# Attention stage: projection and feed-forward products made in pairs in the scores' tile shape, scores placed by key tile

### What is the reference?

```python
# x: (16, 2048, 1024) float32; 16 heads of 64; causal attention
x = x + 0.5 * ffn(layernorm(x))
x = x + attn(layernorm(x))
x = x + 0.5 * ffn(layernorm(x))
# attn: q, k, v = x @ W.T + b
#       softmax(q k^T / 8, causal) v, then @ Wp.T + bp
# ffn:  x @ W_shared.T + (two gate weights, normalised) * (x @ W_expert.T) + bias
```

### Which lines change?

Products are taken two at a time from the list. Such a pair is made by `halves`: in phase 0 the first product's upper 64 rows of the contraction and the second's lower 64 rows run beside each other, 8 matmuls each; in phase 1 the two are swapped. Both products begin together and end together. A cycle of the new order has two steps of attention and one such pair (or half of one, `cycle(True)`), or a single product beside it. The scores of one key tile are an entry of their own (`sc`), the values of two steps are made together at the end of a cycle, and the tile of exponentials has three buffers in place of two. `bc` is four matmuls of 32 columns into the first bank of the scores in place of one into bank 6 or 7. The last 22 products, not 26, are left behind attention.

```diff
-LAG = 2
+NPT = 3
 def valued(k):
-    if k >= NQUAD:
-        return [k - LAG]
-    m = k - START[QUADS[k][4]]
-    if m < 2:
-        return [k - LAG] if k >= LAG else []
-    return [] if m % 2 else [k - LAG, k - LAG + 1]
+    return [k - 2, k - 1] if k >= 2 else []
...
+    def cycle(half):
...
+        if is_diag(k - 2):
+            out.append(("mk", k - 2))
+        out.append(("sc", k - 1, 0))
+        now = split
+        if not now:
+            now = pair()
+            out.append(("half", now[0], now[2], 0, NDC))
+        out.append(("sc", k - 1, 1))
+        if k < NQUAD:
+            out.append(("sc", k, 0))
+        if is_diag(k - 1):
+            out.append(("mk", k - 1))
+        if split or not half:
+            out.append(("half", now[0], now[2], 1, NDC - 2))
+        if k < NQUAD:
+            out.append(("sc", k, 1))
+        if split or not half:
+            out.append(("half", now[0], now[2], 1, NDC))
+        spread()
+        out.append(("vl", k))
+        if split or not half:
+            x, between, y = now
...
+                out.extend([x, y] + follow(x) + follow(y) + between)
+        if is_end(k - 1):
+            out.append(("oe", ended))
...
+        k += 2
...
+        due = pace() + credit
+        if not pair() or due > 2.5 * NDC * MATMUL:
+            credit -= NDC * MATMUL
+            single()
+        elif due < 1.5 * NDC * MATMUL and k < NQUAD:
+            cycle(True)
+            credit = 0.0
+        else:
+            cycle(False)
+            credit = max(-0.0, due - 2 * NDC * MATMUL)
...
+            def halves(x, y, phase, upto):
+                start = done.get((x, phase), 0)
+                done[x, phase] = upto
+                done[x] = done[y] = DCN
+                if not phase and not start:
+                    begin(x)
+                    begin(y)
+                if phase and not start:
+                    e.wait_ge(p_half, HALVES[x])
+                upper, lower = (x, y) if not phase else (y, x)
+                for dc in range(start, upto):
+                    a, b = operands(upper, dc)
+                    m = e.matmul(sbank(upper), a[0:64], b[0:64], start=(phase == 0 and dc == 0),
+                                 stop=(phase == 1 and dc == DCN - 1))
+                    a, b = operands(lower, dc)
+                    n = e.matmul(sbank(lower), a[64:128], b[64:128], start=(phase == 0 and dc == 0),
+                                 stop=(phase == 1 and dc == DCN - 1))
+                if not phase:
+                    n.then_inc(p_half, 1)
+                elif upto == DCN:
+                    was_filled(m, y)
+                    was_filled(n, x)
...
                 elif kind == "bc":
-                    bank_free(en)
+                    e.wait_ge(a_ex, 2 * SPREAD_AT[u] + 1)
+                    if u:
+                        e.wait_ge(a_ln, u)
                     e.wait_ge(v_ds, u + 1)
-                    was_filled(e.matmul(sbank(en), SEL[:, 0 if u // HPN % 4 else 1, :], DSB[:, u % 2, :],
-                                        start=True, stop=True), en)
+                    for g in range(4):
+                        i = e.matmul(PS[32 * g:32 * g + 32, S_BANK, :],
+                                     SEL[:, 0 if u // HPN % 4 else 1, 32 * g:32 * g + 32], DSB[:, u % 2, :],
+                                     start=True, stop=True)
+                    i.then_inc(p_bc, 1)
```

More of the change, by code:

```diff
@@ L325, in tensor_work, with follow, feeds @@
-    return 240 + n + 120 * bool(v) + 0.62 * sum(sum(step_cols(q)) for q in v)
+    return 190 + 1.05 * sum(step_cols(k)) if k < NQUAD else 0
 MATMUL = 213
 NDC = 8
+def follow(e):
+    if e[0] == "f" and e[1] == 0 and e[2] >= 8:
+        return [("hs", 1, e[2], e[3])]
+    if e[0] == "p":
+        return [("hs", 2, e[1], e[2])]
+    return []
+def feeds(light, e):
+    if light[0] == "ol":
+        return e[0] == "p" and e[1] // 4 == light[1]
+    if light[0] != "t":
+        return False
+    if e[0] == "f":
+        return light[1] == 2 * e[1] and light[2] == e[2]
+    return e[0] in ("q", "k", "v") and light[1] == 1 and light[2] // 4 == (e[1] // 4 if e[0] == "v" else e[1])
@@ L332, in make_order @@
 def make_order():
     other = a_order() + c_order()
+    heavy = [e[0] in HEAVY for e in other]
+    first = other.index(("v", 3, 1))
+    last = len(other)
+    left = LEFT
+    while left:
+        last -= 1
+        left -= heavy[last]
+    total = sum(heavy[first + 1:last])
+    ready = [sum(heavy[first + 1:other.index(("v", 4 * i + 3, 1)) + 1]) + 6 for i in range(NCHUNK)]
     out = []
-    k = avail = before = loaded = 0
+    pos = k = avail = before = loaded = ended = p = hold = wait = pend = 0
@@ L338, in make_order @@
+    credit = 0.0
     stored = set()
+    ends, stores = [], []
+    split = None
     def loads():
         nonlocal loaded
-        while loaded < NUNIT and START[loaded + 1] <= avail and START[PRED[loaded] + 1] <= max(0, k - LAG):
+        while loaded < NUNIT and START[loaded + 1] <= avail and PRED[loaded] < ended:
             out.append(("al", loaded))
             loaded += 1
[L347 to L422, removed]
@@ L423, in make_order, with counted @@
+    def counted(e):
+        nonlocal p, hold, wait, avail, pend, before
+        p += 1
+        hold -= 1
+        wait -= 1
+        if wait == 0:
+            avail = pend
+            loads()
         for s in stores:
@@ L432, in make_order, with single, pair @@
             hold, before = wait + 4, START[HPN * (e[1] // 4)]
[L433 to L436, removed]
+    def single():
+        nonlocal pos
+        e = other[pos]
+        pos += 1
+        out.append(e)
+        out.extend(follow(e))
+        if pos > first:
+            counted(e)
+    def pair():
+        n = pos + 1
+        while n < last and not heavy[n]:
+            n += 1
+        if n >= last or any(feeds(t, other[n]) for t in other[pos + 1:n]):
+            return None
+        return other[pos], other[pos + 1:n], other[n]
@@ new lines, in free, with spread @@
+    def free():
+        return k == NQUAD or k < avail and (hold < 0 or k < before)
+    def spread():
+        while ends:
+            u = ends.pop(0)
+            out.append(("bc", u))
+            stores.append([u, 4])
+    def cycle(half):
+        nonlocal k, pos, split, ended
+        if is_diag(k - 2):
[20 more added lines that the diff above has]
+            x, between, y = now
+            pos += 2 + len(between)
+            if y[0] == "f" and any(t[0] == "gb" for t in between):
+                out.extend([x] + between + [y] + follow(x) + follow(y))
+            else:
+                out.extend([x, y] + follow(x) + follow(y) + between)
+        if is_end(k - 1):
+            out.append(("oe", ended))
+            ends.append(ended)
+            ended += 1
+        loads()
+        if split or not half:
+            counted(x)
+            counted(y)
+            split = None
+        else:
+            split = now
+        k += 2
@@ new lines, in pace @@
+    def pace():
+        slow = 0
+        for i in range(QUADS[min(k, NQUAD - 1)][4] // HPN, NCHUNK):
+            until = ready[i + 1] if i + 1 < NCHUNK else total
+            todo = range(k - 1, START[HPN * (i + 1)])
+            ahead = max(1, until - p) * NDC * MATMUL + sum(tensor_work(q) for q in todo)
+            slow = max(slow, ahead / max(1, sum(scalar_work(q) for q in todo)))
+        return slow * (scalar_work(k - 1) + scalar_work(k)) - tensor_work(k - 1) - tensor_work(k)
+    while pos < len(other):
+        e = other[pos]
+        if not heavy[pos]:
+            if e[0] == "ol":
+                while loaded_by(e[1]) not in stored:
+                    if ends:
+                        spread()
+                    u = stores.pop(0)[0]
+                    out.append(("os", u))
+                    stored.add(u)
+            out.append(e)
+            pos += 1
+            continue
+        if pos <= first or pos >= last or k > NQUAD:
+            single()
+            if pos >= last and ends:
+                spread()
+            continue
+        if k == 0 and free():
+            out.extend([("sc", 0, 0), ("sc", 0, 1)])
+            k = 2
+            single()
+            continue
+        if not free():
+            single()
+            continue
+        if split:
+            cycle(True)
+            credit = 0.0
+            continue
+        due = pace() + credit
+        if not pair() or due > 2.5 * NDC * MATMUL:
+            credit -= NDC * MATMUL
+            single()
+        elif due < 1.5 * NDC * MATMUL and k < NQUAD:
+            cycle(True)
+            credit = 0.0
+        else:
+            cycle(False)
+            credit = max(-0.0, due - 2 * NDC * MATMUL)
@@ L437, in make_order @@
+    assert k > NQUAD and not ends
+    for u, _ in stores:
+        out.append(("os", u))
     return out
+LEFT = 22
 ORDER = make_order()
@@ L456 @@
 for _e in ORDER:
[L457 to L459 removed]
+    if _e == ("sc", 0, 0):
```

(90 more changed lines are left out.)

66 lines of the change are left out of this document (38 added, 28 removed).

### Where does the old version spend its time?

One profiled execution on the slowest core, in us unless ns is written; L12 is line 12 of the kernel. 1 busy time (PEld: TensorE's weight loads), 2 busy tenths in 40 slices (PEclk: granted clock), 3 DMA queues, 4 the chain that ended last, 5 costly groups with the idle time before them and its releaser, 6 DMA issues.

```text
span 1230.6 us, 28817 instructions; the slowest of 8 cores (1218.8 to 1230.6 us)
## 1 busy us (share of the span) xinstructions
PE 1144.3 (93%) x9038; PEld 444.0 (36%) x9038; DVE 699.1 (57%) x1239; ACT 740.6 (60%) x937; POOL 533.1 (43%) x794
## 2 busy tenths in 40 slices
PE   4779988988999999999999999999999989999997
PEld 2334433333333333333333333333333333333343
DVE  6674777765556356445535654457555555455465
ACT  3352233556677677677667556576777757776711
POOL 5623654246146224504612626435718162625352
PEclk9799999999999999999999999999999989999999
DMA  9979657796366357537534655645665573637142
GB/s 281 327 247 295 174 145 165 197 240 143 110 159 187 104 154 199 139 111 186 158 105 117 176 125 181 179 125 149 187 190 133 193 225 110 208 97 239 29 153 86
DMA packets 206760, 206.93 MB, mean 168 GB/s; under 512 B 127251, under 2 KB 171795, under 8 KB 206614
## 3 DMA queue, kind: packets, MB, share of 16 engines
q1 hardware_dynamic: 198560, 200.85, 58.9%
q10 hardware_dynamic: 8054, 4.25, 1.2%
HBM read 117.23 MB, written 66.85 MB: 150 GB/s over the span
## 4 chain that ended last, share of the span: by engine, by line
PE 76%; DVE 9%; issue 6%; DMA 3%; ACT 2%; SPq 2%; POOL 1%; DVEq 0%; ACTq 0%; POOLq 0%
PE PS L1103 48%; PE PS L1022 11%; PE PS L1045 11%; PE PS L1053 5%; DVE BNS L1183 2%; PE PS L1167 1%; DMA ATT<-wte 1%; DVE VST L1265 1%; DMA XC<-x 1%; DVE PT L1290 1%; DVE QKS L1254 1%; DVE XC L1239 1%; ACT PT L1394 1%; SPq L954 1%; DVE XN L1212 1%
## 5 line engine op out<-in xcount | busy, mean ns | idle before, releaser
L1394 ACT ACTIVATE PT<-PS,MB 128x1024 bf16<-128x1024 f32 (+3 forms) x428 | 401.5, 989 | 147.0 <-PE PS L1022 146.3
L867 POOL TENSOR_TENSOR SQ<-QKS 128x256 bf16<-128x256 bf16 x256 | 166.2, 672 | 237.2 <-DVE QKS L1254 200.5
L1103 PE MATMUL PS<-XT,WQKV 128*128 128x512 bf16 x1024 | 243.8, 384 | 6.5 <-DVE QKS L1254 4.2
L1103 PE MATMUL PS<-WF,XT 128*128 128x512 bf16 x1024 | 247.2, 386 | 2.7 <-DVE VST L1265 1.2
L1394 ACT ACTIVATE ATT<-PS,MB 128x1024 bf16<-128x1024 f32 x212 | 193.8, 965 | 65.1 <-PE PS L1022 64.8
L881 POOL TENSOR_TENSOR OTT<-OS,RR 128x256 bf16<-128x256 f32 x124 | 89.4, 742 | 321.4 <-ACT RR L1405 321.4
L1022 PE MATMUL PS<-ATT 64*128 64x512 bf16 (+3 forms) x1280 | 182.0, 353 | 4.4 <-ACT PT L1394 3.3
L837 POOL TENSOR_TENSOR XC<-XC,BF 128x256 f32<-128x256 f32 x192 | 137.2, 747 | 58.2 <-DVE XN L1212 58.2
L1103 PEld LDWEIGHTS PS<-XT,WQKV 128*128 128x128 bf16 x1024 | 92.3, 98 | 138.8 <-issue 44.5
L1103 PEld LDWEIGHTS PS<-WF,XT 128*128 128x128 bf16 x1024 | 92.7, 99 | 135.0 <-issue 43.0
L1103 PE MATMUL PS<-WQKV,XT 128*128 128x512 bf16 x512 | 123.7, 381 | 8.2 <-DVE VST L1265 7.0
(11 more groups left out here) (107 smaller groups left out, 1072.8 us busy)
## 6 DMA issues: line engine op xcount, KB each, us to landing
XC<-x SPq DMA_DIRECT2D x30, 512.0 KB, 7.0
x1d<-XC SPq DMA_DIRECT2D x30, 512.0 KB, 5.1
XC<-x1d SPq DMA_DIRECT2D x18, 512.0 KB, 7.1
out<-XC SPq DMA_DIRECT2D x18, 512.0 KB, 3.4
ATT<-qd SPq DMA_DIRECT2D x64, 128.0 KB, 4.0
ATT<-kd SPq DMA_DIRECT2D x16, 512.0 KB, 5.4
ATT<-vd SPq DMA_DIRECT2D x16, 512.0 KB, 6.3
od<-OTT SPq DMA_DIRECT2D x62, 128.0 KB, 2.8
```

What stands on the lines that cost most here:

```text
L867: i = e.tensor_tensor(SQ[:, m % 8, f], q[:, f], q[:, f], ALU.mult)
L1103: m = e.matmul(sbank(en), a, b, start=(dc == 0), stop=(dc == DCN - 1))
L1394: e.activation(ptile(k)[:, 2 * m:2 * m + 2, off:512], PS[:, S_BANK + 2 * m:S_BANK + 2 * m + 2, off:512], AF.Exp, bias=MB[:, u // HPN, hp % ...
```

### How fast was the old version?

| what | before |
|---|---|
| time, median of 3 runs | 1229.4 us (1227.41 to 1357.74) |
| profiled execution: own time beside span of the slowest core | not given apart; span 1230.6 us (cores 1218.8 to 1230.6) |
| TensorE (PE) busy | 1144.3 us, 93% |
| VectorE (DVE) busy | 699.1 us, 57% |
| ScalarE (ACT) busy | 740.6 us, 60% |
| GpSimd (POOL) busy | 533.1 us, 43% |
| granted TensorE clock, mean of die 0 and die 1 | 0.986 and 0.982 |
| chain that ended last | PE 76%, DVE 9%, issue 6%, DMA 3% |

### What did the forecast say?

TensorE was taken as the bound: 53 us saved on tile-shape changes, less 26 and 16 us for read-outs and 0 to 5 us for logarithm waits, net 6 to 11 us, plus a shorter tail: 1214 us, range 1180 to 1248.

### Did it help?

The kernel now needs 5.2% more time.

| | median | runs | ratio to before |
|---|---|---|---|
| before | 1228.6 us | 4 | |
| changed, first timing | 1294.1 us | 4 | 1.0524, 95% interval 1.0496 to 1.0553 |
| changed, timed again beside the first experiments (before: 1231.5 us there) | 1295.5 us | 5 | 1.0527, 1.0495 to 1.0558 |

The change makes the kernel 5.2% slower, some 65 us. The page of the changed kernel: span, busy time, the slices of PE and of its granted clock, and the chain that ended last.

A forecast was written before the change was run, and what follows sets the result against it.

The forecast's parts named there:

- TensorE bounds this stage: From 300 to 1100 us TensorE is busy nearly throughout; waits for read-out of its product banks come to only 12.4 us.
- The saving on changes of tile shape: On TensorE's path, 864 changes of tile shape become 380; 484 fewer at 0.11 us save 53 us.
- a pair of products streams in the time of two whole ones: On TensorE, a pair costs no extra stream time if its row tiles overlap as those of the scores do.
- Both banks of a pair must be read out before the next pair: Between pairs, two reads of 0.75 us plus hand-overs make about 1.65 us; losses of 26 and 16 us.
- The strongest way to the slower side: VectorE's queue stands before the two reads in most cycles, 0.5 us each: 80 us in place of 42, hence 1258 us.
- The step that failed first: Between pairs, TensorE's other work covers the read-outs: 1.7 us for full steps, about 1.25 us at 64 diagonal ones.
- The second: At the row sums, which go by the scores' bank, waits for the logarithm cost about 0 to 5 us.
- the shorter tail behind attention: Behind attention, four products less to wait behind give a little more gain beyond the net 6 to 11 us.

The follow-up runs named there:

- the first experiments: Four follow-ups beside 13 runs of the kernel before: changed kernel unedited 1295.5 us, its products whole 1266.4 us, short read-outs in it 1239.8 us, in the kernel before 1206.6 us.

### Why was the prediction wrong?

The forecast was 1214 us, with 1180 to 1248 as its range; the kernel took 1294 us where the kernel before takes 1229 us. The main cause of the loss is waits on TensorE that the change makes: for the read-out of both product banks before a pair can start, and for exponentials where score tiles stand in a row. Between the first and the last score a count over TensorE's rows in the two traces gives 84 us more of waits (78.2 to 162.0 us) and 30 us more of short losses between groups of one tile shape (6.7 to 36.9 us), half of them the start of waits. Against them stand 63 us less at changes of tile shape (106.0 to 42.9 us), and 5 us more of stream go with them; together 56 of the 57 us between the two traces. A slightly lower granted clock is in these numbers; it can make at most 11 us. Two experiments split the 65 us between the medians. With the two products of a pair made whole again, each in its own bank, and all else of the change kept, the kernel took 1266.4 us: making them in pairs costs 29 us net. With that, and with the score tiles of the half cycles (two steps of attention with one product) spread between pieces of the product, it took 1244.9 us: score tiles in a row, which wait for exponentials, cost another 21.5 us there. Some 15 us stay; the same count gives 13 us for them, 23 us of it hand-overs of whole products in the new cycle and 5 us stream, less 15 us of waits.

- That TensorE bounds this stage, and that a gap on it is lost time, was right: its busy share fell from 93 to 87% while the span grew.
- The saving on changes of tile shape was put at 484 changes of 0.11 us, 53 us. It came: the traces have 885 changes before and 345 after, at 0.11 to 0.12 us each in both, so 540 went and 54 to 63 us with them, without or with what the stream lost inside the groups. The Trainium skill, in "TensorEngine Tiling (Array Packing)", section "Key Properties", says that changing the tiling mode drains TensorE; the trace agrees, with about 0.10 us more from start to start where the row sums are followed by another shape (0.32 against 0.22 us).
- That a pair of products streams in the time of two whole ones was right: two half matmuls of 512 columns start every 0.215 us.
- Both banks of a pair must be read out before the next pair, and this was put at 1.65 us after a pair's end and 42 us in all. The reads end 1.63 to 1.72 us after it on average, but the next pair starts another 0.15 us later at the earliest, so the floor is near 1.85 us. It binds in 61 of the 67 gaps that hold nothing but values, sums and one score tile, matmuls for 1.19 us on average (in the other 6 the pair starts later still); the waits in the 67 come to 31 us. The strongest way to the slower side, VectorE's queue standing before the two reads, did not happen: the first read starts a mean 0.30 to 0.34 us after a pair's end in every kind of gap, at most 0.72 us. Its 1258 us also leave out what the forecast gained by the shorter tail; 80 in place of 42 us makes 1252 from 1214.
- The step that failed first is that TensorE covers the read-outs "with values, sums and one score tile". 33 of the 145 gaps between pairs hold a norm, gate or bound product as well. It takes one of the two banks and must itself be read out before a pair, which needs both, can start. Such a gap lasts 4.77 us for 2.39 us of matmuls, and the waits behind these products grew from 16.5 to 35.7 us; with the products made whole they are 5.8 us. A pair behind a single product, which also takes a bank, waits for reads as well: 6 times, some 9 us. The Trainium skill, in "TensorEngine Tiling (Array Packing)", section "Gotcha 1: PSUM Pressure", says that row tiling raises the pressure on PSUM, as different row tiles write to different banks. The traces agree: TensorE's idle time before dense products of the cycle is 58.1 us with half products and 6.4 us with whole ones in the same order. With read-outs of 64 in place of 512 columns the changed kernel gained 55.7 us and the kernel before 24.9 us, so 31 us of the loss hang on read-outs.
- The second is that waits for ScalarE were put at 0 to 5 us, at the spread of the row sums (there for the logarithm) alone. Exponentials end 33.0 us of idle time before scores, where it was 3.9 us before, and 18.7 us before the spread; but there the kernel before waited too, for read-outs, and waits before the spread grew only from 18.4 to 23.2 us. The forecast went by the full cycle and left out the half one, where three score tiles stand in a row and the third waits for the exponential of the first; 12 of the 14 pairs in half cycles show two such waits, mostly of about 1.1 and 1.4 us. With TensorE's part of the spread left out only 16 us went, 13 of them its own stream, so its place is no main cause.
- The rest of the forecast's gain, some 4 to 9 us, was to come from the shorter tail behind attention. Outside the stretch from the first to the last score the changed kernel took 1.3 us more, so it did not come.

### What carries over to other kernels?

Two products that share the array end together, so with two banks both must be read, and with any small product in between also that one, before the next pair can start; pair them where other work fills the time of two read-outs after every pair (here 1.85 us, for 1.19 us of work), the rare gaps included. When an order is rewritten to save hand-overs, look in it for the places where two consumers of the same buffer now stand side by side: here 28 of 160 cycles cost 21.5 us. When gaps are added up over a stage, keep those at changes of tile shape apart from the others: here the changes kept their price of 0.11 to 0.12 us each, while all short gaps taken together fell by only 33 us (112.8 to 79.8 us), for short waits had come up elsewhere.

### What did the runs show of the hardware?

- Half contractions of 64 rows, two beside each other, keep the pace of whole ones, although every product has twice the weight loads: weight loading was busy for 517.9 us in place of 444.0 us and cost TensorE nothing that the pace shows (0.215 us from start to start).
- Score tiles and half products follow each other at the pace of one stream: four score matmuls of 512 columns, two beside each other, took 0.43 us from their start to the next half product's where nothing was waited for. So between equal shapes there is no fixed cost: 448 of the 727 boundaries of this kind show under 0.01 us.
- A change of tile shape took 0.11 to 0.12 us on average, from the end of one stream to the next start (at most 0.13 us counted of each), alike with 885, 345 and 1072 of them between the first and the last score (94.1, 40.4 and 113.8 us).
- In 61 of the 67 gaps between pairs that hold only values, sums and a score tile, the next pair's first matmul started 0.15 us after the end of VectorE's second read.
- The mean granted clock of the changed kernel was about 0.01 lower (0.974 to 0.980 by core against 0.982 to 0.988), with products whole about as before (0.985 to 0.992). What part of the 29 us this makes was not measured apart; it is at most 13 us, by the share of the time that the clock is below full in the core where it is lowest.
